# A fused two-layer convolution kernel on Trainium2: taps handed between engines, three more first slots, and a new order of the last four strips

## The chip, the cores and the metric

One Trainium2 chip, 8 cores. Each core runs the same program on 4 of the 32 images; no core talks to another. The metric is the device time of the slowest core in microseconds (us); lower is better. Besides TensorE, VectorE, ScalarE and GpSimd, the fifth engine SyncE (SP) only issues DMAs.

## The reference, cut to what matters

```
def layer0(x):  y = conv3x3(sign(groupnorm(x)), sign(w0));   return x + y
def layer1(x):
    h  = einsum('oc,bchw->bohw', w_in, groupnorm(x))         # 64 -> 256 channels
    hp = irfft2(rfft2(8x8 patches of h) * fft_params)        # a filter per channel and frequency
    h  = conv3x3_depthwise(hp, w_dw)                         # 256 channels, 9 taps each
    x1, x2 = split(h)                                        # 128 + 128
    return x + einsum('oc,bchw->bohw', w_out, gelu(x1) * x2)
out = layer1(layer0(x))          # x: 32 x 64 x 128 x 128, float32
```

## The kernel before, in words

An image is cut in 16 strips of 8 rows, so a core has N = 64 strips (0 to LAST = 63). The program of each engine is one list, made by a loop over steps t. In step t several strips are in work at once: strip t is mixed by w_in (`mix`, two halves q), strip t-1 goes back from frequencies to pixels (`pixels`, L733, four calls: half q, channel half c), strip t-3 gets its taps, strip t-4 is joined, gated, projected and added to its residual, and strip t+19 gets the binary convolution of layer 0 (`conv`, L682 to L692).

The nine taps of the depthwise convolution of strip n are split. For the first 128 channels (`sums[0]`, called A) TensorE does two of the three columns of taps: `pe_taps` (L744) multiplies by diagonal matrices what SP's DMAs have copied into `band` (L311, 12 copies per strip); VectorE adds the third column, taps 2, 5 and 8, one instruction over 8 rows x 128 = 1024 elements each, the last of them into `gate`. For the other 128 channels (`sums[1]`, called B) ScalarE writes tap 0 (`seed`, L555), VectorE adds taps 1 to 7 (the last goes into `second`), ScalarE makes tap 8 as `product` (`multiply`, L560), and GpSimd adds `product` to `second` (`join`, L412). All instructions of VectorE here are L919; their order in a strip is the string ORDER, `BBBBBABABA`. From strip FOURTH = 42 SP copies four more pieces per strip (`copy_fourth`, L317), by which TensorE takes tap 5 as well in the same matmuls, and VectorE has 9 instructions. In the last four strips (from TAIL = 60) TensorE does all three columns.

Then GELU of `gate` (ScalarE, L570), `gate *= second` (GpSimd, L418), projection by w_out into the one PSUM bank `side` (TensorE, L769), copy to `projected` (ScalarE, L582), residual add (GpSimd, L422), store by SP (L363).

One step's order, engine by engine, as far as the prediction follows it:

- TensorE: mix(t,0), pixels(t-1,0,0), turn, start_taps(t-3), mix(t,1), pixels(t-1,0,1), spectrum, pixels(t-1,1,0), project(t-4), pixels(t-1,1,1), conv(t+19).
- ScalarE: seed(t-3), gelu(t-4), copy_mixed(t,0), keep_pixels(t-1,0,0), keep_turned, multiply(t-3), copy_mixed(t,1) (L522), keep_pixels(t-1,0,1) (L533), keep_spectrum, keep_pixels(t-1,1,0), keep_projection(t-4), keep_pixels(t-1,1,1), keep_conv, and statistics or signs of later images.
- GpSimd: join(t-4), gate_part(t-4), frame(t,0) (L405), residual(t-4), frame(t,1), conv_part (L426).
- SP: lower_rows(t-2), upper_rows(t-1), the stores of strip t-4, in some steps loads.

Three waits matter. `pixels` has one PSUM bank, `fresh`, so each call waits until ScalarE has kept the one before (semaphore `kept`). `multiply(n)` overwrites `product` and waits for the join of the strip before:

```
            def multiply(n):
                act.wait_ge(joined, n)
```

And `start_taps(n)` waits until VectorE has done the A taps of strip n-1, as `seed(n)` waits for its B taps.

Before the loop, strips 0 to 18 get their layer-0 convolution by `first_conv` into PSUM banks that are otherwise `sums`, and VectorE adds them (L925). In steps 0 to 2 VectorE does `frame` itself (L894).

Of the kernel before, what the change touches and what calls it, by code (L numbers as in the profile page):

```python
# [36 lines left out]
FIRST_CONVS = CONV_LEAD  # L37
FIRST_STATS = STAT_LEAD // 2
FIRST_SIGNS = (SIGN_LEAD + 1) // 2
FIRST_FRAMES = 3  # L40
# [15 lines left out]
FOURTH_ORDER = "BBBBABBBA"  # L56


def vector_ops(n):

    if n == LAST:
        return [(1, tap, 4 * q, 4) for tap in range(SEED_TAP + 1, ADDED_TAP) for q in range(2)]
    if n >= TAIL:
        return [(1, tap, 0, PS) for tap in range(SEED_TAP + 1, ADDED_TAP)]
    fourth = n >= FOURTH
    taps = {"A": iter([tap for tap in A_TAPS if not fourth or tap != FOURTH_TAP]), "B": iter(range(SEED_TAP + 1, ADDED_TAP))}
    return [(int(which == "B"), next(taps[which]), 0, PS) for which in (FOURTH_ORDER if fourth else ORDER)]


def count_ops():  # L70
    counts = [0]
    for n in range(N):
        counts.append(counts[-1] + len(vector_ops(n)))
    return counts


OPS_BEFORE = count_ops()


# [9 lines left out]
def taps_done(n, c):  # L89

    if n < 0:
        return 0
    mine = [i for i, op in enumerate(vector_ops(n)) if op[0] == c]
    return OPS_BEFORE[n] + (max(mine) + 1 if mine else 0)

# [5 lines left out]
def side_work(t):  # L101
# [14 lines left out]
    if t + CONV_LEAD < N:  # L116
        out["conv"] = t + CONV_LEAD
# [14 lines left out]
def bank_uses():  # L132

    order = [(-1, name) for name in ("M0", "G", "M1", "T", "S0", "S1", "D")]
    for t in range(N + 4):
# [16 lines left out]
def preact_layers(nc, x, w0, w_in, w_dw, w_band, fft, w_out, square, pick, out):  # L152
    ctx = ExitStack()
    with ctx:
# [19 lines left out]
        from_side = sb("from_side", [128, BANK])  # L174
        projected = sb("projected", [128, BANK])
# [38 lines left out]
        last_bank = [side, fresh[:, :, :].rearrange("p r w -> p (r w)")]  # L214
# [36 lines left out]
        last_started = sem("last_started")  # L251
        last_joined = sem("last_joined")
        last_gated = sem("last_gated")
# [6 lines left out]
        joined = sem("joined")  # L260
        gated = sem("gated")
# [27 lines left out]
        def strip_ready(eng, n, c):  # L289

            if n % STRIPS == STRIPS - 1:
                eng.wait_ge(kept, 4 * n + 4)
# [3 lines left out]
            if n % RING == RING - 1:  # L296
                eng.wait_ge(bottom_padded, n // RING + 1)

        @block.sync
        def _(sp):  # L300
# [6 lines left out]
            def copy_rows(n, dy):  # L307

                top = PS * (n % RING) + dy
                for g in range(4):  # L310
                    sp.dma_start(band[QUAD * dy:QUAD * dy + QUAD, n % BAND_RING, g],  # L311
                                 plane[QUAD * g:QUAD * g + QUAD, 0, top:top + PS, :]).then_inc(band_in[n % BAND_RING], 16)
# [8 lines left out]
            def upper_rows(n):  # L321
                sp.wait_ge(kept, 4 * n + 3)
                sp.wait_ge(top_padded, n // RING + 1)
                if n >= BAND_RING:
# [28 lines left out]
            for t in range(N + 3):  # L353
# [5 lines left out]
                if real(t - 4):  # L359
                    n = t - 4  # L360
                    sp.wait_ge(result_done, n + 1)
                    for p in range(2):
                        sp.dma_start(rows_in(out, p, n, 1), strip_x(n)[64 * p:64 * p + 64]).then_inc(stored[(n // 2) % X_RING], 16)  # L363
# [6 lines left out]
            for q in range(2):  # L370
                sp.wait_ge(last_result, q + 1)
                for p in range(2):
                    sp.dma_start(rows_in(out, p, LAST, 1)[:, 2 * q:2 * q + 2, :],
                                 strip_x(LAST)[64 * p:64 * p + 64, 2 * q:2 * q + 2, :]).then_inc(last_stored, 16)
# [6 lines left out]
        def _(pool):  # L381
# [671 lines left out]
```

## Time and profile before

| | us |
|---|---|
| median of 3 runs | 951.25 |
| all three | 973.84, 951.24, 951.25 |
| the profiled execution, its own time | 951.55 |
| its span on the slowest core (core 5), first to last instruction | 949.8 |
| busy in the span: TensorE / VectorE / ScalarE / GpSimd | 903.4 / 821.8 / 703.5 / 723.3 |
| mean granted TensorE clock, core 5 | 0.992 |

The profile follows one execution on the slowest core, and the other cores' spans are 946.4 to 949.7 us. Its own time is 1.75 us longer than its span. The shares are means over the whole span, and the matmuls' ends are modelled, so TensorE's 95% does not by itself say that TensorE is the limit.

### The profile page before, as it was taken

The page shows a single profiled execution, that of the slowest core. Times are in us where ns is not written, and L with a number is a line of the kernel's source. Part 1 is how long each engine was busy: PE and PEld are TensorE (multiplying, and loading weights), DVE is VectorE, ACT ScalarE, POOL GpSimd, SP SyncE. Part 2 cuts the span into 40 slices and gives each one's busy share as a digit, 9 for nine tenths or more (in the row PEclk, how much of TensorE's full clock was granted, in tenths as well). Part 3 has the DMA queues.
Part 4 walks back from the last instruction along what each step waited for, and adds up shares of the span by engine and source line. Part 5 has one row for each costly group of instructions (what it writes and reads, how often), then busy time and mean ns, then how long its engine had stood idle before and what let it go on. Part 6 is the DMA issues. An engine that isn't in the chain of part 4 may idle for free.

```text
span 949.8 us, 18426 instructions; the slowest of 8 cores (946.4 to 949.8 us)
## 1 busy us (share of the span) xinstructions
PE 903.4 (95%) x6831; PEld 532.0 (56%) x6831; DVE 821.8 (87%) x725; ACT 703.5 (74%) x1030; POOL 723.3 (76%) x379
## 2 busy tenths in 40 slices
PE   1989999999999999999999999999999999999975
PEld 0346656565565556556565655555666666666531
DVE  0664999999989999999999999999999999999866
ACT  3756878878878887887778777777778787777642
POOL 0002689888888988888898889888888888888853
PEclk9999999999999999999999999999999999999988
DMA  9919668887777977676676757557788888878743
GB/s 186 228 22 199 140 148 186 180 173 165 162 170 168 197 172 175 144 169 154 145 167 157 160 135 167 135 114 169 162 203 189 200 192 193 201 181 203 161 103 88
DMA packets 127325, 155.78 MB, mean 164 GB/s; under 512 B 17716, under 2 KB 100228, under 8 KB 127236
## 3 DMA queue, kind: packets, MB, share of 16 engines
q1 hardware_dynamic: 127236, 154.61, 73.3%
q8 instruction: 54, 0.88, 0.4%
q14 instruction: 35, 0.29, 0.1%
HBM read 25.96 MB, written 16.78 MB: 45 GB/s over the span
## 4 chain that ended last, share of the span: by engine, by line
POOL 67%; issue 19%; PE 9%; SPq 2%; DMA 1%; DVE 1%; ACT 1%; POOLq 0%; ACTq 0%; DVEq 0%
POOL filtered L405 25%; POOL second L412 15%; POOL gate L418 15%; POOL X L426 6%; POOL X L422 6%; PE fresh L733 2%; PE sums L682 1%; SPq L339 1%; PE sums L690 1%; PE sums L744 1%; PE mixed_h L723 1%; DMA X<-in_x 1%; PE mixed_h L744 1%; SPq L311 1%; PE fresh L790 1%
## 5 line engine op out<-in xcount | busy, mean ns | idle before, releaser
L919 DVE SCALAR_TENSOR_TENSOR sums<-plane,w_dw_sb,sums 128x1024 f32<-128x1024 f32 (+1 forms) x492 | 610.2, 1272 | 72.4 <-ACT sums L555 64.2
L733 PEld LDWEIGHTS fresh<-sq,filtered 128*128 128x128 f32 x2048 | 249.3, 192 | 103.9 <-ACT plane L533 53.4
L733 PE MATMUL fresh<-sq,filtered 128*128 128x128 f32 x2048 | 296.3, 288 | 8.1 <-ACT plane L533 8.1
L405 POOL TENSOR_TENSOR filtered<-copied_h,gains 128x1024 f32<-128x1024 f32 x122 | 289.5, 2373 | 4.1 <-PE fresh L733 2.4
L744 PE MATMUL sums<-band,diagonals 96*32 96x512 f32 (+1 forms) x2064 | 234.6, 595 | 3.2 <-DMA band<-plane 1.2
L533 ACT COPY plane<-fresh 128x512 f32<-128x512 f32 x256 | 150.7, 589 | 44.5 <-PE fresh L733 40.5
L422 POOL TENSOR_TENSOR X<-projected,X 128x512 f32<-128x512 f32 x63 | 80.9, 1285 | 115.3 <-ACT projected L582 115.3
L418 POOL TENSOR_TENSOR gate<-second,gate 128x1024 f32<-128x1024 f32 x63 | 149.1, 2367 | 13.4 <-ACT gate L567 3.9
L522 ACT COPY copied_h<-mixed_h 128x1024 f32<-128x1024 f32 x122 | 122.6, 1005 | 39.6 <-PE mixed_h L723 39.6
L412 POOL TENSOR_TENSOR second<-product,second 128x1024 f32<-128x1024 f32 x63 | 150.6, 2390 | 0.0
L723 PE MATMUL mixed_h<-w_in_sb,spectra 64*128 64x256 f32 x1024 | 145.2, 402 | 0.9 <-DVE filtered L894 0.9
L744 PEld LDWEIGHTS sums<-band,diagonals 96*32 96x32 f32 (+1 forms) x2064 | 61.0, 109 | 129.9 <-issue 126.4
L723 PEld LDWEIGHTS mixed_h<-w_in_sb,spectra 64*128 64x128 f32 x1024 | 88.1, 186 | 74.2 <-issue 64.0
L560 ACT ACTIVATE product<-plane,w_dw_sb 128x1024 f32<-128x1024 f32 x64 | 73.6, 1151 | 30.3 <-POOL second L412 30.2
L919 DVE SCALAR_TENSOR_TENSOR second<-plane,w_dw_sb,sums 128x1024 f32<-128x1024 f32 (+1 forms) x65 | 81.9, 1261 | 0.7
L426 POOL TENSOR_TENSOR X<-from_side,X 128x512 f32<-128x512 f32 x45 | 58.5, 1300 | 29.9 <-ACT from_side L499 29.9
L919 DVE SCALAR_TENSOR_TENSOR gate<-plane,w_dw_sb,sums 128x1024 f32<-128x1024 f32 x60 | 76.5, 1275 | 0.0
L555 ACT ACTIVATE sums<-plane,w_dw_sb 128x1024 f32<-128x1024 f32 x64 | 71.5, 1117 | 2.2 <-DVE second L919 2.2
L769 PE MATMUL side<-gate,w_out_sb 128*64 128x512 f32 x252 | 68.9, 625 | 0.0
L708 PE MATMUL side<-sq,turned 128*128 128x128 f32 x512 | 67.8, 275 | 0.2 <-ACT stat L479 0.2
L582 ACT COPY projected<-side 128x512 f32<-128x512 f32 x63 | 37.0, 587 | 38.2 <-PE side L769 38.2
L570 ACT ACTIVATE gate<-gate 128x1024 f32<-128x1024 f32 x60 | 62.9, 1049 | 0.0
(85 smaller groups left out, 687.2 us busy)
## 6 DMA issues: line engine op xcount, KB each, us to landing
band<-plane SPq DMA_DIRECT2D x768, 130.0 KB, 2.5
X<-in_x SPq DMA_DIRECT2D x64, 256.0 KB, 5.8
result<-X SPq DMA_DIRECT2D x126, 128.0 KB, 2.5
band<-plane SPq DMA_DIRECT2D x72, 129.8 KB, 2.4
stat_x<-in_x SPq DMA_DIRECT2D x32, 256.0 KB, 6.1
filtered<-in_w SPq DMA_DIRECT2D x1, 288.0 KB, 6.4
result<-X SPq DMA_DIRECT2D x4, 64.0 KB, 2.1
sq<-in_square SPq DMA_DIRECT2D x2, 64.0 KB, 6.8
```

Of the source, the lines that this page charges most:

```text
L405: nc.gpsimd.tensor_tensor(filtered[:, u % UNITS, :, :], copied_h[:, u % 2, :, :], gains[:, :].unsqueeze(1).broadcast_to([128, 4, 2 * HID]) ...
L412: nc.gpsimd.tensor_tensor(second[:, :, :], product[:, :, :], second[:, :, :], ALU.add).then_inc(joined, 1)
L418: nc.gpsimd.tensor_tensor(g, flat(second[:, :, :]), g, ALU.mult).then_inc(gated, 1)
L422: nc.gpsimd.tensor_tensor(flat(strip_x(n)), projected[:, :], flat(strip_x(n)), ALU.add).then_inc(result_done, 1)
L426: nc.gpsimd.tensor_tensor(flat(strip_x(m)), from_side[:, :], flat(strip_x(m)), ALU.add).then_inc(x1_done, 1)
L522: nc.scalar.copy(copied_h[:, u % 2].rearrange("p a b -> p (a b)"), mixed_h[:, :, :, :].rearrange("p a b c -> p (a b c)")).then_inc(copied, 1)
L533: nc.scalar.copy(plane[:, c, top:top + 4, 1:W + 1], fresh[:, :, :]).then_inc(kept, 1)
L560: nc.scalar.activation(product[:, :, :], window(n, 1, ADDED_TAP, 0, PS), ACT.Copy, scale=w_dw_sb[:, 1, ADDED_TAP:ADDED_TAP + 1]).then_inc( ...
L723: last = nc.tensor.matmul(mixed_h[:, p, i, :], spectra[64 * p:64 * p + 64, n % 2, 2 * q + i, :], w_in_sb[64 * p:64 * p + 64, :], start=Tru ...
L733: last = nc.tensor.matmul(fresh[:, r, :], filtered[:, u % UNITS, 2 * (r % 2) + r // 2, HID * c:HID * c + HID], to_pixels, start=True, stop ...
L744: last = nc.tensor.matmul(rows[QUAD * g:QUAD * g + QUAD], diagonals[0:deep, 4 * dx + g, :], band[0:deep, n % BAND_RING, g, 4 * q:4 * q + 4 ...
L919: nc.vector.scalar_tensor_tensor(out=goes, in0=window(n, c, tap, row, rows), scalar=w_dw_sb[:, c, tap:tap + 1], in1=there, op0=ALU.mult, o ...
```

## The change

What it does, in four parts.

1. First slots. Strips 19 to 21 also get their layer-0 convolution through `first_conv` (in steps 0 to 2, at other places in TensorE's order), and VectorE adds them; the `conv` of the loop starts in step 3. `from_side` and `projected` become one buffer, `staged`, with waits in `keep_conv` and `keep_projection`.
2. Strips 0 to 25 ("early"). The upper four rows of tap 7 of B leave VectorE: ScalarE makes them as `half_product` right after `product`, and GpSimd adds them to `second` after the first add of `join`; `joined` now counts the second add. VectorE does the lower four rows. The last row of TensorE's middle column (taps 1, 4, 7 of A) goes to VectorE, as three instructions of 128 elements.
3. Strips 26 to 59 have the fourth copy (before: 42 to 59). In strips 26 to 41 ("shared") the last two rows of the middle column go to VectorE (three instructions of 256 elements), which has tap 5 less.
4. The last steps, from t = 63, are written out by hand on each engine. VectorE's taps of strips 60 to 63 follow one string; strip 63 has buffers of its own, its frame(63,1) runs on VectorE, halves of strips 61 to 63 go through GELU separately, and `side` takes some of the pixels.

```diff
-FIRST_CONVS = CONV_LEAD
+FIRST_FRAMES = 3
+FIRST_CONVS = CONV_LEAD + FIRST_FRAMES
-FOURTH = N - CONV_LEAD - 3
+FOURTH = N - STAT_LEAD - 2
+SHARED_ROW = 6
+SHARED_STRIPS = N - CONV_LEAD - 3
+SHARED_TAPS = (1, 4, 7)
+SHARED_ORDER = "BBBBaBaBaBAA"
+EARLY_ORDER = "BBBBBbAaAaBaA"
+EARLY_ROW = 7
+def middle_row(n):
+    return EARLY_ROW if early(n) else SHARED_ROW if shared(n) else PS
...
+TAIL_ORDER = "0000000" "11111212122" "L2L2R2LRLRLRLLRRR"
+TAIL_STRIPS = {"0": (TAIL, 0, PS), "1": (TAIL + 1, 0, PS), "2": (TAIL + 2, 0, PS), "L": (LAST, 0, 4), "R": (LAST, 4, 4)}
...
             def join(n):
                 pool.wait_ge(tapped, taps_done(n, 1))
                 pool.wait_ge(product_done, n + 1)
+                if early(n):
+                    nc.gpsimd.tensor_tensor(second[:, :, :], product[:, :, :], second[:, :, :], ALU.add).then_inc(half_joined, 1)
+                    pool.wait_ge(half_joined, n + 1)
+                    pool.wait_ge(half_product_done, n + 1)
+                    nc.gpsimd.tensor_tensor(second[:, 0:4, :], half_product[:, :, :], second[:, 0:4, :], ALU.add).then_inc(joined, 1)
+                    return
...
             def keep_conv(m, t):
                 act.wait_ge(side_full, USES[t, "C"])
                 act.wait_ge(x1_done, m - FIRST_CONVS)
+                act.wait_ge(result_done, max(t - 3, 0))
...
             def multiply(n):
-                act.wait_ge(joined, n)
+                if n == LAST:
+                    strip_ready(act, n, 1)
+                    act.wait_ge(framed, 2 * LAST + 1)
+                else:
+                    act.wait_ge(joined, n)
...
+                if early(n):
+                    nc.scalar.activation(half_product[:, :, :], window(n, 1, ADDED_TAP - 1, 0, 4), ACT.Copy,
+                                         scale=w_dw_sb[:, 1, ADDED_TAP - 1:ADDED_TAP]).then_inc(half_product_done, 1)
...
                 for dx in range(columns):
                     deep = 4 * QUAD if dx == 0 and fourth_copy(n) else 3 * QUAD
+                    there = middle_row(n) - 4 if dx == 1 and q else 4
...
+                if t == 0:
+                    first_conv(CONV_LEAD)
                 if "step" in work:
                     spectrum(USES[t, "D"])
                 if real(t - 1):
                     pixels(t - 1, 1, 0)
+                if 0 < t < FIRST_FRAMES:
+                    first_conv(CONV_LEAD + t)
...
+            tail = ops_before(TAIL)
+            add_taps(tail, tail + 4)
+            frame(LAST, 1)
+            add_taps(tail + 4, len(OPS))
```

TensorE's order from t = 63 (each line is a call, in this order):

```diff
+            mix(LAST, 0)
+            pixels(LAST - 1, 0, 0)
+            start_taps(TAIL)
+            pixels(LAST - 1, 1, 0)
+            project(TAIL - 1)
+            pixels(LAST - 1, 1, 1)
+            side_bank(USES[N, "P"])
+            pixels(LAST, 0, 0, side_rows)
+            pixels(LAST, 0, 1)
+            pixels(LAST, 1, 0, side_rows)
+            tail_taps(TAIL + 1, 0)
...
+            project(TAIL)
+            pixels(LAST, 1, 1)
+            tail_taps(TAIL + 1, 1)
+            tail_taps(TAIL + 2, 0)
+            tail_taps(TAIL + 2, 1)
+            project(TAIL + 1)
+            tail_taps(LAST, 0)
+            tail_taps(LAST, 1)
+            project(TAIL + 2)
+            last_project(0)
+            last_project(1)
```

Between the two halves of `start_taps(TAIL)` stand mix(63,1) and pixels(62,0,1).

## Rows read from the trace of the kernel before

**Rows 1.** Busy time by stretch, middle and end: start:end, length, busy us (count) by engine

```profile
300.00:400.00 100.00, 100.00 (x773) 58.63 (x766) 94.07 (x82) 80.60 (x117) 87.13 (x44) 1.00 0.77 172
870.00:950.00 80.00, 62.73 (x456) 31.50 (x447) 60.67 (x58) 37.97 (x53) 48.64 (x24) 0.90 0.56 127
```

**Rows 2.** Timeline of GpSimd in one middle step: start us, us, instruction, idle before

```profile
312.82 2.39 POOL L412 TENSOR_TENSOR second<-product,second 128x1024 f32<-128x1024 f32 x1
315.35 2.37 POOL L418 TENSOR_TENSOR gate<-second,gate 128x1024 f32<-128x1024 f32 x1
...
321.73 1.28 POOL L422 TENSOR_TENSOR X<-projected,X 128x512 f32<-128x512 f32 x1 [1.69 <-ACT projected L582]
322.96 2.38 POOL L405 TENSOR_TENSOR filtered<-copied_h,gains 128x1024 f32<-128x1024 f32 x1
...
326.54 2.41 POOL L412 TENSOR_TENSOR second<-product,second 128x1024 f32<-128x1024 f32 x1
```

**Rows 3.** Timeline of GpSimd, three of the joins (the 1st, 26th, 42nd)

```profile
102.78 2.37 POOL L412 TENSOR_TENSOR second<-product,second 128x1024 f32<-128x1024 f32 x1
...
450.39 2.38 POOL L412 TENSOR_TENSOR second<-product,second 128x1024 f32<-128x1024 f32 x1
...
670.55 2.37 POOL L412 TENSOR_TENSOR second<-product,second 128x1024 f32<-128x1024 f32 x1
```

**Rows 4.** Timeline of ScalarE in one middle step

```profile
328.99 1.15 ACT L560 ACTIVATE product<-plane,w_dw_sb 128x1024 f32<-128x1024 f32 x1
330.80 1.01 ACT L522 COPY copied_h<-mixed_h 128x1024 f32<-128x1024 f32 x1 [0.66 <-PE mixed_h L723]
331.88 0.59 ACT L533 COPY plane<-fresh 128x512 f32<-128x512 f32 x1
```

**Rows 5.** Timeline of TensorE in one middle step

```profile
312.32 3.64 PE L744 MATMUL sums<-band,diagonals 96*32 96x512 f32 x32
...
318.88 1.13 PE L733 MATMUL fresh<-sq,filtered 128*128 128x128 f32 x8
319.94 1.08 PE L769 MATMUL side<-gate,w_out_sb 128*64 128x512 f32 x4
```

**Rows 6.** Timeline of ScalarE in the fifth step (t = 4)

```profile
107.63 1.17 ACT L560 ACTIVATE product<-plane,w_dw_sb 128x1024 f32<-128x1024 f32 x1
108.68 1.02 ACT L522 COPY copied_h<-mixed_h 128x1024 f32<-128x1024 f32 x1
109.57 0.62 ACT L533 COPY plane<-fresh 128x512 f32<-128x512 f32 x1
```

**Rows 7.** Timeline of TensorE in the second and the fifth step

```profile
74.88 1.16 PE L733 MATMUL fresh<-sq,filtered 128*128 128x128 f32 x8 [0.68 <-ACT plane L533]
...
110.33 1.13 PE L733 MATMUL fresh<-sq,filtered 128*128 128x128 f32 x8 [0.31 <-ACT plane L533]
```

**Rows 8.** Groups by line with shapes kept apart: busy us, mean ns, idle before

```profile
L919 DVE SCALAR_TENSOR_TENSOR sums<-plane,w_dw_sb,sums 128x1024 f32<-128x1024 f32 x480 | 602.2, 1285 | 68.8 <-ACT sums L555 60.6
...
L426 POOL TENSOR_TENSOR X<-from_side,X 128x512 f32<-128x512 f32 x45 | 58.5, 1300 | 29.9 <-ACT from_side L499 29.9
...
L919 DVE SCALAR_TENSOR_TENSOR sums<-plane,w_dw_sb,sums 128x512 f32<-128x512 f32 x12 | 8.0, 752 | 3.6 <-ACT sums L555 3.6
```

**Rows 9.** Timeline of VectorE, the starts of two successive steps

```profile
312.52 2.61 DVE L919 SCALAR_TENSOR_TENSOR sums<-plane,w_dw_sb,sums 128x1024 f32<-128x1024 f32 x2 [0.73 <-ACT sums L555]
...
326.25 2.62 DVE L919 SCALAR_TENSOR_TENSOR sums<-plane,w_dw_sb,sums 128x1024 f32<-128x1024 f32 x2 [0.73 <-ACT sums L555]
```

**Rows 10.** Timeline of VectorE at the end

```profile
891.96 7.91 DVE L919 SCALAR_TENSOR_TENSOR sums<-plane,w_dw_sb,sums 128x1024 f32<-128x1024 f32 x6 [0.83 <-ACT sums L555]
...
905.54 7.91 DVE L919 SCALAR_TENSOR_TENSOR sums<-plane,w_dw_sb,sums 128x1024 f32<-128x1024 f32 x6 [4.36 <-ACT sums L555]
...
931.42 8.00 DVE L919 SCALAR_TENSOR_TENSOR sums<-plane,w_dw_sb,sums 128x512 f32<-128x512 f32 x12 [3.58 <-ACT sums L555]
...
945.67 0.42 DVE L979 TENSOR_TENSOR X<-fresh,X 128x256 f32<-128x256 f32 x1 [0.43 <-PE fresh L779]
```

More of the change, by code:

```diff
@@ L56 @@
 FOURTH_ORDER = "BBBBABBBA"
[L59 to L77, printed above, removed]
+SHARED_ORDER = "BBBBaBaBaBAA"
+EARLY_ORDER = "BBBBBbAaAaBaA"
+EARLY_ROW = 7
 def fourth_copy(n):
@@ L86, in band_copies, with shared, early, closes_second @@
     return sum(16 if fourth_copy(m) else 12 for m in range(n % BAND_RING, n + 1, BAND_RING))
[L89 to L94, printed above, removed]
+def shared(n):
+    return fourth_copy(n) and n < SHARED_STRIPS
+def early(n):
+    return n < FOURTH
+def middle_row(n):
+    return EARLY_ROW if early(n) else SHARED_ROW if shared(n) else PS
+def closes_second(n, tap):
+    return tap == (ADDED_TAP - 2 if early(n) else ADDED_TAP - 1)
+def vector_ops(n):
+    fourth = fourth_copy(n)
+    taps = {"A": iter([tap for tap in A_TAPS if not fourth or tap != FOURTH_TAP]), "B": iter(range(SEED_TAP + 1, ADDED_TAP)),
+            "a": iter(SHARED_TAPS)}
+    rows = {"A": (0, PS), "B": (0, PS), "a": (middle_row(n), PS - middle_row(n)), "b": (4, 4)}
+    if early(n):
+        taps["B"] = iter(range(SEED_TAP + 1, ADDED_TAP - 1))
+        taps["b"] = iter([ADDED_TAP - 1])
+        return [(int(which in "Bb"), next(taps[which]), *rows[which]) for which in EARLY_ORDER]
+    order = SHARED_ORDER if shared(n) else FOURTH_ORDER if fourth else ORDER
+    return [(int(which == "B"), next(taps[which]), *rows[which]) for which in order]
+TAIL_ORDER = "0000000" "11111212122" "L2L2R2LRLRLRLLRRR"
+TAIL_STRIPS = {"0": (TAIL, 0, PS), "1": (TAIL + 1, 0, PS), "2": (TAIL + 2, 0, PS), "L": (LAST, 0, 4), "R": (LAST, 4, 4)}
+def all_vector_ops():
+    ops = [(n, *op) for n in range(TAIL) for op in vector_ops(n)]
+    taps = {which: iter(range(SEED_TAP + 1, ADDED_TAP)) for which in TAIL_STRIPS}
+    for which in TAIL_ORDER:
+        n, row, rows = TAIL_STRIPS[which]
+        ops.append((n, 1, next(taps[which]), row, rows))
+    return ops
+OPS = all_vector_ops()
+def ops_before(n):
+    return min(i for i, op in enumerate(OPS) if op[0] == n)
+def taps_done(n, c, row=None):
+    return max([i + 1 for i, op in enumerate(OPS) if op[:2] == (n, c) and row in (None, op[3])] or [0])
 def real(n):
@@ L352, in _, with store @@
                 load_stat(g)
-            for t in range(N + 3):
+            def store(n):
+                sp.wait_ge(result_done, n + 1)
+                for p in range(2):
+                    sp.dma_start(rows_in(out, p, n, 1), strip_x(n)[64 * p:64 * p + 64]).then_inc(stored[(n // 2) % X_RING], 16)
+            for t in range(N):
                 work = side_work(t)
@@ L359, in _ @@
                 if real(t - 4):
[L360 to L363, printed above, removed]
+                    store(t - 4)
                 if t % 2 == 0 and X_RING <= (t + 26) // 2 < GROUPS:
@@ L369, in _ @@
                         load_stat(g + STAT_RING)
[L370 to L374, printed above, removed]
+            lower_rows(LAST - 1)
+            upper_rows(LAST)
+            lower_rows(LAST)
+            store(TAIL)
+            store(TAIL + 1)
+            store(TAIL + 2)
+            sp.wait_ge(last_result, 1)
+            last_store(sp, 0)
             for k in range(X_RING):
@@ L444, in _ @@
                     conv_part(work["conv"], t)
+            join(TAIL - 1)
+            gate_part(TAIL - 1)
+            frame(LAST, 0)
+            join(TAIL)
+            gate_part(TAIL)
+            residual(TAIL - 1)
+            residual(TAIL)
+            join(TAIL + 1)
+            gate_part(TAIL + 1)
+            residual(TAIL + 1)
+            join(TAIL + 2)
+            gate_part(TAIL + 2)
+            upper = last_second[:, 0:4, :]
+            pool.wait_ge(tapped, taps_done(LAST, 1, 0))
+            pool.wait_ge(last_product_done, 1)
+            nc.gpsimd.tensor_tensor(upper, last_product[:, 0:4, :], upper, ALU.add).then_inc(last_joined, 1)
+            pool.wait_ge(last_joined, 1)
+            pool.wait_ge(tail_gelu, 5)
+            nc.gpsimd.tensor_tensor(last_gate[:, 0:BANK], flat(upper), last_gate[:, 0:BANK],
+                                    ALU.mult).then_inc(last_gated, 1)
         @block.scalar
@@ L609, in _ @@
                     seed(t - 3)
[L610 removed]
+                if real(t - 4):
                     gelu(t - 4)
@@ L908, in add_taps @@
                         dve.wait_ge(started, n + 1)
-                    there = sums[c][:, row:row + rows, :]
+                    there = (second_sums(n) if c else sums[0])[:, row:row + rows, :]
                     goes = there
@@ L914, in add_taps @@
                             dve.wait_ge(side_full, USES[n + 3, "P"])
-                    if c and tap == ADDED_TAP - 1:
+                    if c and closes_second(n, tap) and n == LAST:
+                        dve.wait_ge(framed, 2 * LAST)
+                        goes = last_second[:, row:row + rows, :]
+                    elif c and closes_second(n, tap):
                         if real(n - 1):
```

265 lines of the change are left out of this document (172 added, 93 removed).

## The prediction

> **What bounds the kernel now.** I read the stretches first, to see which regimes there are. In the middle TensorE is busy all the time, VectorE 94%, GpSimd 87%, ScalarE 81%; in the last 80 us TensorE has 62.7 us of 80 and nothing is full [rows 1]. So the middle has at least three engines near their limit, and a part that moves work between them has to be followed around the cycle of a step, not counted in busy time.
>
> The timeline of GpSimd gives the step. From one join to the next it is 326.54 - 312.82 = 13.72 us [rows 2], and the joins of strips 0 to 25 take 450.39 - 102.78 = 347.61 us for 25 steps (mean 13.90), those of 25 to 41 take 670.55 - 450.39 = 220.16 us for 16 (mean 13.76) [rows 3]. In TensorE's timeline each group begins as the one before ends, also around the rows that I show [rows 5]: TensorE's own work and its starts fill 13.72 us. VectorE stands idle 0.73 us a step until ScalarE has written the seed [rows 9], GpSimd 1.69 us until ScalarE has copied the projection [rows 2]. So TensorE sets the pace in the middle, and the others have about 0.5 to 0.9 us of room, which is what the change draws on.
>
> The last 60 us are bound by order: VectorE has three long waits for seeds, of which two are shown, 4.36 and 3.58 us [rows 10].
>
> **First slots, about -1.0 us.** In steps 1 and 2 TensorE waits 0.68 us for ScalarE between pixels(t-1,1,0) and pixels(t-1,1,1) [rows 7]. The convolution now stands just there, so each of the two steps gets shorter by that wait, 1.4 us. In step 0 the convolution moves ahead of the spectrum that the next step needs, which takes back about 0.4 us. Three copies on ScalarE and three adds on GpSimd go, both idle there. The ends are 0 and -2.
>
> **Strips 0 to 25, about +23 us.** Busy time first. TensorE's tap block of 3.64 us holds four pieces (two columns, two halves) [rows 5]; one row of four less in one piece is 3.64 / 4 / 4 = 0.23, with the starts about -0.2 us a step. On VectorE 1024 elements take 1285 ns and 512 take 752 [rows 8], so 1.04 ns an element and about 0.22 us apart from them: a row of 128 is 0.35 us, some 0.31 where starts overlap. The half tap saves 0.53, three rows cost 0.93: +0.4 us on VectorE. GpSimd gets a second add of 512 elements, 1.30 us by the same instruction of L426 [rows 8], and ScalarE half a product. No engine is over 13.7 us by that, and the sum would say that TensorE's 0.2 us is won.
>
> But `joined` is now given after the second add, and multiply(t-3) waits for it. Behind multiply on ScalarE stand copy_mixed(t,1) and keep_pixels(t-1,0,1), and for the latter waits TensorE's pixels(t-1,1,0), as `fresh` is one bank. Behind that stands project(t-4), for it waits residual(t-4), and behind that on GpSimd frame(t,1), conv_part and the next join. This is a ring once around per step. Its price:
>
> - join start to a dependent start on GpSimd: 315.35 - 312.82 = 2.53 us [rows 2]; the second add 1.30 [rows 8]; together 3.83;
> - multiply to pixels(t-1,1,0): the profile has one step where ScalarE was late and TensorE waited for it: 107.63 to 108.68 to 109.57 on ScalarE, 110.33 on TensorE, that is 2.70 us [rows 6, 7];
> - the half product between them: no row has it. A whole one keeps ScalarE 1.05 us [rows 6], so the ends are half of that, 0.5, and 0.7; I take 0.55, as half sizes on ScalarE are near half (0.59 against 1.01 for the copies [rows 4]);
> - pixels(t-1,1,0) to project 1.06 [rows 5]; project to residual 321.73 - 319.94 = 1.79 [rows 2, 5]; residual to next join 326.54 - 321.73 = 4.81 [rows 2].
>
> The sum is 3.83 + 2.70 + 0.55 + 1.06 + 1.79 + 4.81 = 14.74, with a signal from GpSimd to ScalarE 14.77 us. The same ring before is 328.99 - 326.54 = 2.45 in the first place, so 12.81 us: 0.91 under the step, hidden. The slack is seen as well: ScalarE stands 0.66 us idle before copy_mixed(t,1) [rows 4]. What is added (1.38 + 0.55 = 1.9 us) is twice the cover. After it TensorE stands idle before pixels(t-1,1,0) about 1.2 us a step, and its 0.2 us is worth nothing.
>
> 25 steps by 14.77 are 369.3 us. In the first of them ScalarE is late through a table load anyway, multiply starts 107.63 - 102.78 = 4.85 us after the join instead of 3.86 [rows 3, 6], so +1.0. What makes steps uneven at the start of an image (25 steps of 13.72 would be 343.0, measured 347.6) goes partly into the new idle time; I leave 0.6. That is 370.9 against 347.6: +23.3 us. In the next step the join is long but multiply is not: 14.2 against 13.76, +0.45. The ends of the ring are 14.6 and 14.95, so +19 and +28 us.
>
> **Strips 26 to 41, about -5.6 us.** TensorE loses two rows of the middle column, 0.43 us a step: 13.29. VectorE loses one instruction and gets three of 256 elements (0.49 each by the same line, 0.44 with overlap): +0.1, so 13.0 busy becomes 13.1. The next limit is a ring over two steps: taps on TensorE at 312.32, VectorE's next strip at 326.25 (13.93 us), its work of 13.73 - 0.73 = 13.0, and then TensorE's taps again [rows 5, 9]: 26.97, with the change 26.97 - 0.43 + 0.13 = 26.67 for two steps, 13.34. I take 13.39, so 0.37 less than 13.76, over 15 steps. SP issues four copies more a step; they hide behind the step, as they already do from strip 42 on in shorter ones. The ends are 0 and -7.
>
> The Trainium skill bears on this part: Perfetto Trace Analysis, "Identifying the Most-Contended Engine", says that busy matmuls are a poor measure of how near TensorE is to its limit. The sum above uses TensorE's groups as back to back, and if they only look so, this part is worth nothing; that is the fourth case below.
>
> **The tail, about -11 us.** VectorE's taps now run in one dense row. 21 whole ones at 7.91 / 6 = 1.32 are 27.7, 14 halves at 8.00 / 12 = 0.67 are 9.3, frame(63,1) about 1.2 (nearest row: 1285 ns for 1024 elements [rows 8]): 38.2 from 891.96 [rows 10], so the last tap ends at 930.2. The seeds come in time if ScalarE follows its list; with a tap block of 5.4 us, 1.06 for each group of pixels and 0.6 to 1.15 for each instruction of ScalarE I get the seed of strip 61 at 899.6 (needed 902.4), of 62 at 906.8 (909), of 63 at 915.3 (916.6). Then a join and a gate of one half (0.75 each, [rows 8]), the projection with its waits 1.1, two adds 0.8: 933.6, and the last store takes what it takes now, 949.8 - 946.1 = 3.7. That is 937.3, or -12.5. With waits between I take -11; ends -13 and -4. The chain that could be late is project(62), which goes through two GpSimd instructions of 2.4 us after the last B tap of strip 62.
>
> **The sum** against the profiled execution: 951.55 - 1.0 + 23.3 + 0.45 - 5.6 - 11 = 957.7 us. The median shown is 951.25, so the two can be taken as one: +0.7%. About 2% (932.2 and 970.3) is what a measurement here can tell from no change; the forecast lies inside.
>
> **Rivals.**
>
> Second case, faster: the longer join stays hidden and TensorE goes on setting the step in strips 0 to 25, at 13.72 - 0.2. For it: before, the wait of multiply for the join hardly shows, and ScalarE and GpSimd both have idle time of the size of what is added. Against it: the same idle times lie in the ring one behind the other, and the ring's slack is 0.91 against 1.9. It decides where the ring is under 13.5. Time: 951.55 - 1.0 - 5.3 - 5.6 - 11 = 928.7.
>
> Third case, slower by over 2%: the ring holds, and in strips 26 to 41 SP's queue becomes the bound. A step with a load has 16 copies, two stores and two loads there. If each took 0.71 us with its waits, the step would be 14.3 instead of 13.39, +0.9 over 15 steps, +13.5: 971. For it: copies for the taps then come late, and TensorE, which has no cover for them, waits. Against it: the loads come only in every second step and end before strip 42's taps.
>
> Fourth case: the ring holds, and the shortened matmuls return nothing in strips 26 to 41: 957.7 + 5.6 = 963.3. For it: a modelled end can hide idle time. Against it: VectorE's and GpSimd's idle times recur by the same amount each step, as they would if a third engine set the pace.
>
> **How the numbers follow.** Forecast 0.77, its own range 949 to 967; second case 0.10; third 0.05; fourth 0.08. The range 947 to 967 holds the first and the fourth and leaves out the second, the third and some of the first's ends. Faster by over 2%: 0.09. Slower by over 2%: 0.05 and the upper end of the first, 0.06. Within 2%: 0.85.
>
> **What would show it.** In the profile after: joins about 14.8 us apart for strips 0 to 25 and 13.4 for 26 to 41; a new wait of ScalarE's multiply for GpSimd's second add, about 1.3 us in each early step; TensorE waiting about a microsecond for ScalarE before pixels(t-1,1,0), and full clock all the same; steps of the same length as before from strip 42; taps on VectorE without long idle times after strip 60. The prediction is wrong if early joins come under 14 us apart, if TensorE waits for `band` in strips 26 to 41, or if the time from VectorE's first tap of strip 60 to the end is not some 46 us (now 57.8).

## The result and the profile after

The changed kernel takes 958.9 us (median of 4 runs, 957.14 to 959.63) against 951.5 us for the kernel before, measured beside it: a ratio of 1.0076, interval 1.0056 to 1.0096. The forecast was 957.7 us in a range of 947 to 967. The profiled execution took 959.63 us, with a span of 957.8 us on its slowest core, which this time is core 4. In some executions the cores of one die run at a lower clock and the time is some per cent longer; the ratios leave those out, the medians do not.

The page of the changed kernel, its first lines:

```profile
span 957.8 us, 18680 instructions; the slowest of 8 cores (952.6 to 957.8 us)
...
PE 890.4 (93%) x6831; PEld 530.9 (55%) x6831; DVE 843.2 (88%) x838; ACT 710.5 (74%) x1053; POOL 751.4 (78%) x402
```

VectorE, ScalarE and GpSimd work longer than before (843.2, 710.5 and 751.4 us against 821.8, 703.5 and 723.3), TensorE less (890.4 against 903.4). From these sums nobody could tell where the 7.4 us went. The joins on GpSimd tell, as in [rows 3]. The three that answer to those rows (start us, us, instruction):

```profile
102.12 2.38 POOL L496 TENSOR_TENSOR second<-product,second 128x1024 f32<-128x1024 f32 x1
...
473.47 2.38 POOL L496 TENSOR_TENSOR second<-product,second 128x1024 f32<-128x1024 f32 x1
...
688.28 2.40 POOL L501 TENSOR_TENSOR second<-product,second 128x1024 f32<-128x1024 f32 x1
```

| stretch, us | before | after | difference | forecast |
|---|---|---|---|---|
| start to the first join | 102.78 | 102.12 | -0.7 | -1.0 |
| 1st to 26th join | 347.61 | 371.35 | +23.7 | +23.3 |
| 26th to 42nd join | 220.16 | 214.81 | -5.4 | +0.45 - 5.6 |
| 42nd join to the end of the span | 279.25 | 269.52 | -9.7 | -11 |

One early step of GpSimd, to be read beside [rows 2]:

```profile
310.95 2.38 POOL L496 TENSOR_TENSOR second<-product,second 128x1024 f32<-128x1024 f32 x1
313.41 1.26 POOL L499 TENSOR_TENSOR second<-half_product,second 128x512 f32<-128x512 f32 x1
314.82 2.37 POOL L510 TENSOR_TENSOR gate<-second,gate 128x1024 f32<-128x1024 f32 x1
...
320.85 1.27 POOL L514 TENSOR_TENSOR X<-staged,X 128x512 f32<-128x512 f32 x1 [1.34 <-ACT staged L710]
322.08 2.38 POOL L488 TENSOR_TENSOR filtered<-copied_h,gains 128x1024 f32<-128x1024 f32 x1
324.40 1.29 POOL L518 TENSOR_TENSOR X<-staged,X 128x512 f32<-128x512 f32 x1
325.65 2.39 POOL L496 TENSOR_TENSOR second<-product,second 128x1024 f32<-128x1024 f32 x1
```

From join to join it is 325.65 - 310.95 = 14.70 us (most are 14.73). L499 is the second add, 1.26 us. And ScalarE in the same step, beside [rows 4]:

```profile
314.71 1.15 ACT L682 ACTIVATE product<-plane,w_dw_sb 128x1024 f32<-128x1024 f32 x1 [1.26 <-POOL second L499]
315.77 0.71 ACT L686 ACTIVATE half_product<-plane,w_dw_sb 128x512 f32<-128x512 f32 x1
316.38 0.99 ACT L635 COPY copied_h<-mixed_h 128x1024 f32<-128x1024 f32 x1
317.27 0.58 ACT L646 COPY plane<-fresh 128x512 f32<-128x512 f32 x1
```

The 0.66 us of idle time before the copy of L635 are gone. In their place ScalarE waits 1.26 us before the product (L682) for the second add, which ended at 314.67. Then the half product (L686) follows, and the rest of its list comes late. The granted clock stays at 1.00 in all four stretches of 100 us from 100 to 500 us. TensorE, beside [rows 5]:

```profile
310.44 3.43 PE L909 MATMUL sums<-band,diagonals 96*32 96x512 f32 x32
...
318.00 1.13 PE L894 MATMUL fresh<-sq,filtered 128*128 128x128 f32 x8 [1.08 <-ACT plane L646]
319.06 1.08 PE L941 MATMUL side<-gate,w_out_sb 128*64 128x512 f32 x4
```

The tap block is 3.43 us instead of 3.64, which is the row taken off it; in exchange TensorE waits 1.08 us for ScalarE's `plane`, every step. The ring closes over 319.06 (projection), 320.85 (residual) and 325.65 (next join).

In strips 26 to 41 TensorE waits once for `plane` (0.7 us) and once for `band` (0.5 us) and otherwise for nothing, its block is 3.22 us, and a step is 581.85 - 568.53 = 13.32 us:

```profile
568.53 2.41 POOL L501 TENSOR_TENSOR second<-product,second 128x1024 f32<-128x1024 f32 x1
...
581.85 2.40 POOL L501 TENSOR_TENSOR second<-product,second 128x1024 f32<-128x1024 f32 x1
```

The end on VectorE, beside [rows 10]. The three waits for seeds are gone:

```profile
911.54 5.26 DVE L1117 SCALAR_TENSOR_TENSOR sums<-plane,w_dw_sb,sums 128x1024 f32<-128x1024 f32 x4 [0.83 <-ACT sums L673]
...
948.28 0.75 DVE L1117 SCALAR_TENSOR_TENSOR copied_h<-plane,w_dw_sb,mixed_h 128x512 f32<-128x512 f32 x1
949.06 1.78 DVE L1175 TENSOR_TENSOR copied_h<-copied_h 128x512 f32<-128x512 f32 x1
950.87 1.63 DVE L1179 TENSOR_TENSOR filtered<-copied_h,filtered 128x512 f32<-128x512 f32 x1
952.43 0.68 DVE L1181 TENSOR_TENSOR X<-side,X 128x512 f32<-128x512 f32 x1
...
953.73 0.42 DVE L1185 TENSOR_TENSOR X<-mixed_h,X 128x256 f32<-128x256 f32 x1 [0.29 <-PE mixed_h L954]
```

### The profile page after: what moved, and what is told of

Its sections match the earlier page's. It is cut to its first block, busy times and chain, and to the rows that moved or that the text cites. A ratio compares the mean times of both kernels' runs of the same rounds, so it can differ in the third digit from the quotient of the medians.

```text
span 957.8 us, 18680 instructions; the slowest of 8 cores (952.6 to 957.8 us)
## 1 busy us (share of the span) xinstructions
PE 890.4 (93%) x6831; PEld 530.9 (55%) x6831; DVE 843.2 (88%) x838; ACT 710.5 (74%) x1053; POOL 751.4 (78%) x402
## 4 chain that ended last, share of the span: by engine, by line
PE 46%; POOL 32%; issue 9%; SPq 6%; DVE 4%; DMA 2%; ACT 1%; POOLq 0%; ACTq 0%; DVEq 0%
PE fresh L894 14%; PE sums L909 11%; POOL filtered L488 9%; PE mixed_h L881 7%; POOL second L496 6%; POOL gate L510 6%; POOL second L499 3%; POOL X L518 3%; POOL X L514 3%; SPq L387 3%; PE side L866 3%; PE side L941 3%; DVE mixed_h L1117 1%; PE sums L840 1%; PE side L860 1%
## 5 line engine op out<-in xcount | busy, mean ns | idle before, releaser
L1117 DVE SCALAR_TENSOR_TENSOR sums<-plane,w_dw_sb,sums 128x1024 f32<-128x1024 f32 (+3 forms) x584 | 613.0, 1072 | 59.3 <-ACT sums L673 48.4
L894 PE MATMUL fresh<-sq,filtered 128*128 128x128 f32 x2032 | 292.3, 287 | 25.6 <-ACT plane L646 25.6
L894 PEld LDWEIGHTS fresh<-sq,filtered 128*128 128x128 f32 x2032 | 245.8, 191 | 124.3 <-issue 73.0
L909 PE MATMUL sums<-band,diagonals 96*32 96x512 f32 (+3 forms) x2064 | 222.8, 571 | 5.9 <-DMA band<-plane 4.2
L514 POOL TENSOR_TENSOR X<-staged,X 128x512 f32<-128x512 f32 x62 | 79.7, 1286 | 92.5 <-ACT staged L710 92.5
L635 ACT COPY copied_h<-mixed_h 128x1024 f32<-128x1024 f32 x121 | 121.0, 1000 | 17.6 <-PE mixed_h L881 17.5
L682 ACT ACTIVATE product<-plane,w_dw_sb 128x1024 f32<-128x1024 f32 x63 | 72.5, 1151 | 55.8 <-POOL second L499 32.8
L1117 DVE SCALAR_TENSOR_TENSOR second<-plane,w_dw_sb,sums 128x1024 f32<-128x1024 f32 x62 | 79.2, 1277 | 0.7
L673 ACT ACTIVATE sums<-plane,w_dw_sb 128x1024 f32<-128x1024 f32 x62 | 69.2, 1116 | 0.2 <-DVE second L1117 0.2
L866 PEld LDWEIGHTS side<-sq,turned 128*128 128x128 f32 x512 | 62.3, 192 | 4.0 <-ACT turned L616 3.3
```

Of the source, the lines that this page charges most:

```text
L514: nc.gpsimd.tensor_tensor(flat(strip_x(n)), staged[:, :], flat(strip_x(n)), ALU.add).then_inc(result_done, 1)
L635: nc.scalar.copy(copied_h[:, u % 2].rearrange("p a b -> p (a b)"), mixed_h[:, :, :, :].rearrange("p a b c -> p (a b c)")).then_inc(copied, 1)
L866: last = nc.tensor.matmul(side[:, 128 * r:128 * r + 128], turned[:, r, :], to_spectrum, start=True, stop=True)
L894: last = nc.tensor.matmul(bank[:, r, :], filtered[:, u % UNITS, 2 * (r % 2) + r // 2, HID * c:HID * c + HID], to_pixels, start=True, stop= ...
L909: last = nc.tensor.matmul(rows[QUAD * g:QUAD * g + QUAD, 0:there], diagonals[0:deep, 4 * dx + g, :], copies[0:deep, g, 4 * q:4 * q + there ...
L1117: nc.vector.scalar_tensor_tensor(out=goes, in0=window(n, c, tap, row, rows), scalar=w_dw_sb[:, c, tap:tap + 1], in1=there, op0=ALU.mult, o ...
```

## The experiments

Each kernel is the changed kernel with the edit shown. Times are medians, and the kernel before was measured beside each group: 953.0 us beside experiments 1 to 4, 953.3 beside 5 to 8, 951.5 beside 9 and 10, as beside the changed kernel. A difference of medians across groups carries these 1.5 to 1.8 us with it; where that matters, the difference by the ratios to the kernel before stands beside it. All ratios given are to the kernel before.

**1. Is the loss in strips 0 to 25?**

```diff
 def early(n):
-    return n < FOURTH
+    return False
```

> The arrangement of strips 0 to 25 is taken back (all of tap 7 and no row of the middle column on VectorE, one add in the join), the other three parts of the change stay. Ring theory (the longer join holds multiply, and by it TensorE, 14.73 us a step): the 25 steps go back to about 13.9 us, the time is 958.9 - 23.7 = 935 us. If the loss were not in this part (in the shared buffer staged, or in the other parts), the time stays near 959.

Measured: 934.9 us (ratio to before 0.9806, interval 0.9791 to 0.9821). From the first to the 26th join it is 348.0 us instead of 371.4. The early arrangement costs 24.0 us by the medians and 25.7 by the ratios (in the profiles the spans are 25.1 apart), and without it the other three parts make the kernel 1.9% faster than before.

**2. Is it the place in the ring, or the work?** The same instructions, with another wait and another place:

```diff
             def multiply(n):
-                if n == LAST:
+                if 0 < n <= FOURTH:
+                    act.wait_ge(half_joined, n)
+                elif n == LAST:
...
+            def multiply_half(n):
+                act.wait_ge(joined, n)
...
                     keep_pixels(t - 1, 1, 1)
+                if real(t - 3) and early(t - 3):
+                    multiply_half(t - 3)
```

> Same work on every engine as the changed kernel. The product of a strip waits only for the first add of the join before it, and the half product is made later on ScalarE, after keep_pixels(t-1,1,1), where ScalarE stands idle 0.84 us a step. Ring theory: both additions leave the ring, it falls from 14.73 to about 12.8, and the next limit is the ring over two steps through VectorE, (14.92 - 1.08 + 13.9) / 2 = 13.87 us by the changed kernel's rows: 958.9 - 25 x 0.86 = 937 us. Rival, VectorE's load (13.9 us of work and 0.8 us of waiting for the seed make 14.7 by themselves): nothing changes, 959. Second rival, GpSimd's 13.4 us of work a step: at least 13.6 us, 932 to 937.

Measured: 939.7 us (0.9860, interval 0.9843 to 0.9876). 19 of the 24 us come back (by the ratios 20.6 of 25.7) with no instruction less. The step is 13.84 us. VectorE's timeline in this kernel shows what holds it now:

```profile
315.99 2.61 DVE L1123 SCALAR_TENSOR_TENSOR sums<-plane,w_dw_sb,sums 128x1024 f32<-128x1024 f32 x2
318.50 0.69 DVE L1081 BATCH_NORM_STATS2 moments<-X 128x6 f32<-128x512 f32 x1
319.11 8.01 DVE L1123 SCALAR_TENSOR_TENSOR sums<-plane,w_dw_sb,sums 128x1024 f32<-128x1024 f32 x8
327.03 1.28 DVE L1123 SCALAR_TENSOR_TENSOR second<-plane,w_dw_sb,sums 128x1024 f32<-128x1024 f32 x1
328.22 0.35 DVE L1123 SCALAR_TENSOR_TENSOR sums<-plane,w_dw_sb,sums 128x128 f32<-128x128 f32 x1
328.61 1.28 DVE L1123 SCALAR_TENSOR_TENSOR gate<-plane,w_dw_sb,sums 128x1024 f32<-128x1024 f32 x1
329.84 2.62 DVE L1123 SCALAR_TENSOR_TENSOR sums<-plane,w_dw_sb,sums 128x1024 f32<-128x1024 f32 x2
```

There is no idle time in it. From 315.99 to 329.84 VectorE works, 13.85 us, so it is the bound itself here. The number is that of the expectation, but the reason is simpler than its ring over two steps: VectorE's own load is enough.

**3. The wait alone.** The half product stays in its place, before the copy:

```diff
+                if 0 < n <= FOURTH:
+                    act.wait_ge(half_joined, n)
...
                 if early(n):
+                    act.wait_ge(joined, n)
                     nc.scalar.activation(half_product[:, :, :], window(n, 1, ADDED_TAP - 1, 0, 4), ACT.Copy,
```

> As the changed kernel, but the product waits only for the first add, and the half product, in its old place behind it, for the second. Ring theory: multiply's 1.05 us leaves the ring, 14.73 - 1.05 = 13.7, so VectorE's 13.87 or the ring decides: 13.9 us a step, 938 us, about the same as with the late half product. Rival of VectorE's load: 959. If only the place on ScalarE mattered and not the wait: 959 too.

Measured: 938.7 us (0.9849, interval 0.9830 to 0.9868), steps of 13.84 us, as in the second. Taking only multiply's 1.05 us out of the ring puts it below VectorE's load; more room in the ring, as in experiment 2, then brings nothing. That agrees with the ring theory, but as both experiments end at VectorE's load, they do not measure the shorter rings themselves.

**4. The other suspect, VectorE's load:**

```diff
-EARLY_ORDER = "BBBBBbAaAaBaA"
-EARLY_ROW = 7
+EARLY_ORDER = "BBBBBbAABA"
+EARLY_ROW = PS
```

> As the changed kernel, but in strips 0 to 25 TensorE does the last row of its middle column again, and VectorE's three instructions of 128 elements are gone: VectorE's work falls from 13.9 to about 12.6 us a step, TensorE's rises by 0.21. Ring theory: VectorE and TensorE are both covered, the step stays at 14.73, 959 us. Rival of VectorE's load: the step falls by 0.9 us or more to 13.8, 936 us.

Measured: 960.4 us (1.0074, interval 1.0057 to 1.0090), unchanged. Steps are 14.73 us, and VectorE and TensorE, the engines whose work was moved, both wait in them, TensorE 0.90 us for `plane` and VectorE for the seed:

```profile
311.46 2.62 DVE L1117 SCALAR_TENSOR_TENSOR sums<-plane,w_dw_sb,sums 128x1024 f32<-128x1024 f32 x2 [2.01 <-ACT sums L673]
...
326.21 2.61 DVE L1117 SCALAR_TENSOR_TENSOR sums<-plane,w_dw_sb,sums 128x1024 f32<-128x1024 f32 x2 [2.02 <-ACT sums L673]
```

It is 2.01 us of idle time a step instead of 0.8. In the changed kernel neither the row taken from TensorE nor that given to VectorE is worth anything.

**5. What sets the step in strips 26 to 41?**

```diff
-SHARED_ROW = 6
+SHARED_ROW = PS
-SHARED_ORDER = "BBBBaBaBaBAA"
+SHARED_ORDER = "BBBBABBBA"
```

> As the changed kernel, but strips 26 to 41 have the fourth copy alone: TensorE does its middle column whole, VectorE has 9 instructions instead of 12 and 1.3 us less work. If TensorE sets the step there (13.31 us with the two rows gone), it goes back to 13.73: 958.9 + 16 x 0.42 = 965.6 us. If the gain of strips 26 to 41 came from VectorE's relief, the time falls or stays: 950 to 959.

Measured: 966.5 us (1.0143, interval 1.0120 to 1.0167), 7.6 us more by the medians than with the rows moved, 6.4 by the ratios; 16 steps by 0.42 us are 6.7. The 16 steps take 220.6 us, what they took before. VectorE's relief is worth nothing and TensorE's 0.42 us a step is worth all of it. TensorE shows no idle time from 540 to 660 us in this kernel, and VectorE 101.6 us of work in those 120. So the matmuls there are as back to back as they look, and the fourth case of the prediction falls.

**6 and 7. The tail, with the first slots and without.** In both `early` is False and FOURTH is 42 again. The second also has

```diff
-FIRST_CONVS = CONV_LEAD + FIRST_FRAMES
+FIRST_CONVS = CONV_LEAD
...
-    if FIRST_FRAMES <= t < N - CONV_LEAD:
+    if t < N - CONV_LEAD:
```

and no first_conv or first_add in steps 0 to 3.

> The tail and the first slots alone; all taps of strips 0 to 59 as in the kernel before. By the traces (first join 0.7 us earlier, from the 42nd join to the end 9.7 us less) the time is 951.5 to 953 less 10.4: 941 to 943 us. If the four parts help each other, less than that comes.

> The new tail alone, in the arrangement of before otherwise; strips 19 to 21 get their convolution in the loop again. By the traces the first slots are worth 0.7 us: 0.7 us more than with tail and first slots. If they are worth what the prediction said, 1.0; this is near what three rounds can tell.

Measured: 941.0 us with the first slots (0.9874, interval 0.9859 to 0.9890), 941.1 us without (0.9870, interval 0.9850 to 0.9890). The tail is worth about 12 us when it stands alone. The first slots can't be told from nothing. The first join is at 103.7 and 103.1 us in these two profiles, and between 101.0 and 106.4 in all of them, so the 0.7 us of the table above is no evidence either.

**8. The third case: SyncE's queue.** All of strips 0 to 41 get the arrangement of 26 to 41 (`early` False, FOURTH = 0).

> Strips 0 to 41 all have the arrangement of strips 26 to 41 (fourth copy, two rows on VectorE, one add in the join). If TensorE sets the step, it is 13.31 us from the start: 958.9 - 26 x (14.73 - 13.31) = 922 us. Rival, SyncE's queue: steps with four loads have 22 issues at about 0.64 us, 14.1 us, and others 18, so on average 12.8; with its waits it becomes the bound in the first 20 strips, the step is 13.7 or more there and the time 930 us or more.

Measured: 956.1 us (1.0038, interval 1.0004 to 1.0071), 21 us more than experiment 1. Its 10 executions lie far apart, 952.0 to 966.0 us. In the profile, among the first 20 steps, 9 take 13.3 us as hoped and 6 take 17.4 to 19.8. A stretch of SyncE's queue there (start us, us, instruction, count):

```profile
211.90 1.34 SPq L434 DMA_DIRECT2D result<-X  x2
213.29 1.33 SPq L417 DMA_DIRECT2D X<-in_x  x2
214.66 1.28 SPq L377 DMA_DIRECT2D stat_x<-in_x  x2
216.04 7.44 SPq L387 DMA_DIRECT2D band<-plane  x12
223.53 3.01 SPq L392 DMA_DIRECT2D band<-plane  x4
226.58 1.35 SPq L434 DMA_DIRECT2D result<-X  x2
228.03 12.35 SPq L387 DMA_DIRECT2D band<-plane  x12
```

From 211.90 to 229.88 stores, loads and copies stand end to end. But the last row hides a gap: its 12 issues take 12.35 us where the 12 before take 7.44. The fourth is issued at 229.88 and the fifth at 235.53, because SyncE waits for ScalarE's `plane`. Its waits of this kind, over the whole span (us in total, times, the longest):

```profile
SPq L387 <- ACT plane L646: 58.5, 39, 5.2
```

By these waits it goes in a circle here: the copies come late, TensorE waits at the tap block, the pixels behind it come late, and SyncE then waits for them. The landing of the copies is longer too. Those issued from 184 to 192 us, behind four loads, take 5.7 to 7.2 us to land, against 2.4 to 2.5 for those of the 8 us before, and the DMA engines' share is 1.02 to 1.06 from 188 to 200 us. TensorE waits at the tap blocks, up to 3.45 us for `band`, and then it runs at a lower clock:

```profile
194.79 4.91 PE L909 MATMUL sums<-band,diagonals 128*32 128x512 f32 x32 [3.45 <-DMA band<-plane]
...
209.47 3.22 PE L909 MATMUL sums<-band,diagonals 128*32 128x512 f32 x32
```

The second block is the same one at full clock, 3.22 us against 4.91. From 191.0 to 194.7 us TensorE is busy for 0.34 us; from 194.7 to 199.7 its granted clock is 0.66 on average, a mix of the 1.2 and 2.4 GHz levels, and in the next stretch it is 1.00 again. From 100 to 200 us the mean is 0.95 and from 200 to 300 it is 0.93. So what comes late here costs more than its wait, 1.7 us more in this block.

**9. Queue or bandwidth?** The same, with ScalarE issuing the later loads of `stat_x`, a half per step, in its idle time:

```diff
+            def load_half(g, p):
+                act.wait_ge(summed, g - STAT_RING + 1)
+                act.dma_start(stat_x[64 * p:64 * p + 64, g % STAT_RING], rows_in(x, p, 2 * g, 2)).then_inc(stat_in[g % STAT_RING], 16)
```

> As the run with all of strips 0 to 41 shared (956.1 us), but ScalarE issues the loads of stat_x from step 3 on, one of the two halves per step, after keep_pixels(t-1,1,1), where ScalarE stood idle 0.84 us. Same bytes, same transfers; SyncE has two issues less in every second step (20 and 18 instead of 22 and 18). If SyncE's queue is what made steps of 17 to 19 us there, they go to 13.3 and the time is about 923 us. If the transfers themselves (192 GB/s, DMA engines 0.88 busy) are the limit, it stays at 945 to 956. If ScalarE's issues come in the way of the seed, 13.6 to 14 us a step, 930 to 940.

Measured: 930.6 us (0.9781, interval 0.9760 to 0.9802), 25 us less with the same bytes, and the lowest median of all (its executions, 928.7 to 933.5 us, overlap those of experiment 10). The first 25 steps go from 372.7 to 339.4 us; after the first, three of them are still 14.1 to 14.9. The stretch from 100 to 200 us in the two, the kernel of experiment 8 first (columns as in [rows 1]; the last three are clock, DMA share, GB/s):

```profile
100.00:200.00 100.00, 92.34 (x697) 54.12 (x698) 84.95 (x86) 75.03 (x107) 79.66 (x40) 0.95 0.88 192
```

```profile
100.00:200.00 100.00, 96.99 (x762) 59.66 (x760) 92.23 (x95) 80.69 (x117) 83.09 (x43) 1.00 0.91 198
```

The DMA engines move more in the fast one, 198 GB/s against 192, at a share of 0.91 against 0.88. So the transfers of the slow one, taken over a stretch, were not at a limit. What is not shown is how much of the 25 us is time of SyncE's queue: the edit takes two issues out of it, and it also sends one half of a load in each step instead of both in one, which spreads the bytes. In the stretch from 184 to 192 us, which is not the same place of a step in the two kernels, the copies land in 3.9 to 5.4 us here and in 5.7 to 7.2 in experiment 8. A run that spreads the loads and leaves them on SyncE would separate the two. The Trainium skill (DMA: Bandwidth & Descriptors, "Rules for kernel authors") says that spreading DMAs over several issuing engines brings no bandwidth and only saves the time of issuing. The means here, 198 and 192 GB/s, are close to each other, which agrees, but they can't tell the queue's time from the spread of the bytes.

The forecast of 923 was too low by 8 us. By the profiles, 4.9 of them lie in the steps to the 26th join, which became 32.0 us shorter than in the changed kernel where 36.9 were counted on, and 4.3 in the first join, which stands at 106.4 here and at 102.1 there; 1.0 comes back in strips 26 to 41. As the first join lies anywhere from 101.0 to 106.4 in the profiles, the edit need not be the cause of its part.

**10. How far the queue allows it.** Experiment 1 with FOURTH = 22, where the loads of `stat_x` have ended.

> As the run without the early arrangement (934.9 us), but fourth copy and two rows on VectorE already from strip 22, where the steps no longer issue loads of stat_x. TensorE theory: 4 steps by 0.42 us less, 933.2 us. If SyncE's queue is too full there, a step or more gets longer and the time is 935 or more.

Measured: 932.9 us (0.9803, interval 0.9783 to 0.9822), 2.0 us less than experiment 1 by the medians but only 0.3 by the ratios, so the times alone do not show the gain. The joins do: the four steps from the 22nd to the 26th join take 13.27, 13.29, 13.85 and 13.29 us, against 13.72, 13.76, 13.98 and 13.73 in experiment 1, together 1.5 us less where 1.7 were expected, and none became longer.

## Why the prediction was right, point by point

**Strips 0 to 25: the mechanism and the size held.** The ring was put at 14.77 us, and it is 14.73. Its pieces: join start to multiply 314.71 - 310.95 = 3.76 (forecast 3.86), the half product 316.38 - 315.77 = 0.61 (0.55), multiply to pixels 318.00 - 314.71 = 3.29 (3.25), pixels to projection 1.06, to the residual 1.79, to the join 4.80. Experiments 1 to 4 show that it is this ring: the loss stays when VectorE's added load is taken away, and most of it goes when only the wait is split; what is left is VectorE's own load.

That the sum of the 25 steps came out so near (371.35 us, forecast 370.9) is in part luck. The ring was 0.04 us a step too long, 1.0 us in all, and the uneven steps cost 2.0 us where 0.6 was left for them: four of the steps take 15.2 us, for a reason that stays open. The first step's extra was 1.1 (forecast 1.0).

**One size in this part was wrong, and it was covered.** VectorE's load was to rise by 0.4 us to 13.4. Three rows of its step in the changed kernel:

```profile
310.64 2.62 DVE L1117 SCALAR_TENSOR_TENSOR sums<-plane,w_dw_sb,sums 128x1024 f32<-128x1024 f32 x2 [0.81 <-ACT sums L673]
...
322.88 0.35 DVE L1117 SCALAR_TENSOR_TENSOR sums<-plane,w_dw_sb,sums 128x128 f32<-128x128 f32 x1
323.26 1.28 DVE L1117 SCALAR_TENSOR_TENSOR gate<-plane,w_dw_sb,sums 128x1024 f32<-128x1024 f32 x1
```

From the first to the end of the last it is 323.26 + 1.28 - 310.64 = 13.90 us. The instructions of 128 elements last 354 ns as forecast (0.35), so the price of one is not the miss. The overlap that I counted on is. The row after the last of them begins 323.26 - 322.88 = 0.38 us after it, not 0.31. The trace of experiment 4, which leaves out just these three, takes the error apart. There VectorE's work in a step, from the first start to the last end, is 322.92 + 1.27 - 311.46 = 12.73 us, so the three rows cost 13.90 - 12.73 = 1.17 us (forecast 0.93). In the kernel before it is 324.24 + 1.27 - 312.52 = 12.99, so the half tap saves 12.99 - 12.73 = 0.26 (forecast 0.53):

```profile
324.24 1.27 DVE L919 SCALAR_TENSOR_TENSOR gate<-plane,w_dw_sb,sums 128x1024 f32<-128x1024 f32 x1
```

The reason is the order. In the steps of these three traces, an instruction on the same `sums` as a whole tap before it starts 1.30 to 1.33 us after that tap, and one on the other `sums` 1.19 to 1.20. The order before alternates five times in a step. With the half tap in it (`BBBBBbAABA`) two of those short starts are long ones, 0.13 us each, which is the missing 0.26. The three small rows take 0.39, 0.27 and 0.38 us to the next start, and one more short start becomes long by them: 1.04 + 0.13 = 1.17. By this the second case was mis-sized too: without the ring the step would not have been 13.5 but VectorE's 13.85, and its 928.7 us would have been about 938, as experiments 2 and 3 measured.

**Strips 26 to 41 held:** 13.31 us where 13.39 was forecast. I named a ring over two steps as the limit; TensorE's own 13.29 was nearer, and experiment 5 shows TensorE as the bound. (The working of that ring adds 13.93 and 13.0 to 26.97; it is 26.93, or 0.02 us less a step.) The sign of being wrong that I gave for this part, a wait of TensorE for `band`, did occur, once and for 0.5 us. Strictly read, it says that this part failed; the lengths of the steps say that it held.

**The first slots: not shown.** Each of steps 1 and 2 did get shorter, from 9.90 to 9.15 us between mixes. But then TensorE waits before its first tap block, where it waited for nothing before:

```profile
89.43 3.43 PE L909 MATMUL sums<-band,diagonals 96*32 96x512 f32 x32 [1.44 <-DVE sums L1117]
```

That is 1.44 of the 1.5 us. I had not asked what is late next. The profile names VectorE for this wait. The only work of VectorE that the block waits for at that point is the add of strip 21, and that ended at 85.05, where TensorE was free from 87.99 on. In experiment 6, which has the first slots too, the profile names the copies of strip 0 for the same wait, and in experiment 8, which lacks them, the block begins with no wait:

```profile
90.82 3.64 PE L909 MATMUL sums<-band,diagonals 96*32 96x512 f32 x32 [1.77 <-DMA band<-plane]
```

So the copies of strip 0 are what comes late next. The forecast of -1.0 is within the scatter, and so is zero.

**The tail held, with a term too small at its end.** From the first tap of strip 60 to the end of the span it is 957.8 - 911.54 = 46.3 us (forecast some 46, before 57.8), and the last tap ends 949.03 - 911.54 = 37.5 us after the first begins (38.2). From there I had 7.1 us to the end, it is 8.8: the last join and gate on VectorE are 1.78 and 1.63 us instead of 0.75 each. Against the other profiles the tail's 9.7 us are rather low: experiment 6 gives 12, and from the 42nd to the 60th join the changed kernel's profile has 224.8 us, near the top of what the profiles have (222.4 to 225.3), with TensorE waiting four times for `band`, 1.9 us in all. The kernel before has 222.9 there. What brings these waits stays open.

**The two other cases.** The fourth fell by experiment 5. The third did not happen in strips 26 to 41, and experiment 8 shows that the case was worth naming: with two loads more in a step the copies did come late, and six of the first 20 steps took 4 to 6 us more than 13.3. The mechanism is only in part the one that I gave, as the queue itself waits for ScalarE in between and the copies take longer to land.

## What to carry to other kernels

A semaphore that counts a longer job hands its length to everybody who waits for it: before you add to a job, list who waits and follow the ring until it comes back, then compare what you add with the ring's slack and not with the idle time of engines. Idle time on three engines can be the same 0.9 us, seen three times. Where such a loss shows, first split the wait; here that gave back 19 of 24 us with no work removed. And count a chain of instructions from start to start as the trace has it in that order, not from the length of one.

## What the runs showed of the hardware that I had not expected

VectorE's additions and products of 512 elements with both inputs in SBUF took 1.78 and 1.63 us while GpSimd ran its own of 1.26 and 1.59 us beside them:

```profile
949.03 1.26 POOL L552 TENSOR_TENSOR copied_h<-copied_h 128x512 f32<-128x512 f32 x1
950.36 1.59 POOL L555 TENSOR_TENSOR filtered<-copied_h,filtered 128x512 f32<-128x512 f32 x1
```

Both of VectorE's end 0.55 us after GpSimd's (950.84 against 950.29, 952.50 against 951.95). In the kernel before, the same join on VectorE took 0.69 us (mean of two) with GpSimd idle but for the last 0.14 us, and of the two gate products behind it one ran beside GpSimd's residual add and one alone:

```profile
L974 DVE TENSOR_TENSOR gate<-second,gate 128x512 f32<-128x512 f32 x2 | 1.9, 984 | 0.4 <-ACT gate L576 0.4
```

The second took 0.68 us, so the first took 1.29 and ended 0.54 us after GpSimd's add. The trace before thus had both prices, where the prediction took 0.75 from another instruction. The Trainium skill (GPSIMD Engine Reference, "Specifications") says that GpSimd's way to SBUF is shared with VectorE and that an instruction of VectorE with two inputs in SBUF contends for it; the trace agrees. The taps, with one input in PSUM, did not slow down beside GpSimd: in the tail of the changed kernel one at 929.66, with GpSimd idle, and one at 936.41, beside GpSimd's gate product, take 1.28 us each.
